# 32-column expert products and value projections beside the values, group ends at slot ends, sliced first weights

## The diff under test

Products and value projections become four matmuls of 32 columns each, into the same bank. In a slot they come right after values and row sums, ahead of the 128-column work. `mm_plan` fills all slots to one common level, leaves the first 22 slots of block 0 without products, and lets a group of 32 end only at the end of a slot. The first weights are loaded in slices of columns. Ahead of the first slot only 2 q, 4 k and 2 value pieces of block 0 are projected, through six banks; the other pieces and the gate logits move into slots of block 0. Loads of `wout` are issued one quarter at a time.

```diff
+PRO_QK = (0, 1, 8, 9, 10, 11)
+PRO_V = (0, 2)
+X0 = {0: (("qk", 12),), 1: (("qk", 13), ("v", 1)), 2: (("qk", 14), ("v", 3)),
+      3: (("qk", 15),), 4: (("qk", 2),), 5: (("qk", 3),), 6: (("qk", 4),),
+      33: (("qk", 5),), 34: (("qk", 6),), 35: (("qk", 7),), 36: (("gl", 0),)}
+M_FIRST = 22
...
+    cost = [slot_cost(i // SLOTS, i % SLOTS) for i in range(NB * SLOTS)]
+    for c in range(M_FIRST):
+        cost[c] = 1000.0
+    lo, hi = 0.0, 40.0
+    for _ in range(60):
+        lev = (lo + hi) / 2
+        if sum(max(0.0, lev - k) for k in cost) < 32 * NG:
+            lo = lev
+        else:
+            hi = lev
+    out, want, at = [], 0.0, 0
+    for k in cost:
+        out.append(at)
+        want += max(0.0, hi - k)
+        to = max(at, min(32 * NG, int(round(want))))
+        if to // 32 > at // 32:
+            to = (at // 32 + 1) * 32
+        at = to
+    out.append(32 * NG)
...
+        self.load_w(g, "wqT", 0, 0, 256, "wqa")
+        self.load_w(g, "wkT", 1, 0, 512, "wka")
+        self.load_w(g, "wvT", 2, 0, 512, "wva")
+        self.load_w(g, "wkT", 1, 512, 512, "wkb")
+        self.load_w(g, "wvT", 2, 512, 512, "wvb")
+        self.load_w(g, "wqT", 0, 256, 768, "wqb")
+        g.dma_start(
+            out=sb["wg"][:].rearrange("p (kt n) -> p kt n", kt=8),
+            in_=dram["wgT"].rearrange("(kt p) n -> p kt n", p=128)
+            ).then_inc(S["wg"], 16)
+        for h in range(4):
+            self.load_wout(g, 0, h)
...
-            if r % 16 == 4 and r // 16 + 1 < NU:
-                self.load_wout(g, r // 16 + 1)
+            if r % 16 in (4, 6, 8, 10) and r // 16 + 1 < NU:
+                self.load_wout(g, r // 16 + 1, (r % 16 - 4) // 2)
...
+    def pe_pro(self, pe):
+        S, xt = self.S, self.xt(0)
+        last = None
+        for th in range(2):
+            pe.wait_ge(S["xn"], th + 1)
+            for kt in range(8):
+                last = pe.transpose(
+                    self.s0b[:, th * 1024 + kt * 128:
+                             th * 1024 + (kt + 1) * 128],
+                    self.xn(0, th)[:, kt * 128:(kt + 1) * 128],
+                    self.sb["ident"][:])
+            last.then_inc(S["pro_full"], 1)
+        pe.wait_ge(S["xt"], 2)
+        n = 2
+        for i in PRO_QK:
+            pe.wait_ge(S["wqa" if i < 8 else "wka"], 16)
+            if n >= 6:
+                pe.wait_ge(S["pro_free"], n - 5)
+            bank = self.BK[PRO_BANK[n % 6]]
+            for kt in range(8):
+                last = pe.matmul(bank[:, 0:256],
+                                 self.wslice(i // 8, kt, (i % 8) * 128, 128),
+                                 xt[:, kt, :], start=(kt == 0),
+                                 stop=(kt == 7))
+            last.then_inc(S["pro_full"], 1)
+            n += 1
+        pe.wait_ge(S["wva"], 16)
+        for i in PRO_V:
+            pe.wait_ge(S["pro_free"], n - 5)
+            bank = self.BK[PRO_BANK[n % 6]]
+            for kt in range(8):
+                last = pe.matmul(bank[:, 0:512],
+                                 xt[:, kt, (i // 2) * 128:(i // 2 + 1) * 128],
+                                 self.wslice(2, kt, (i % 2) * 512, 512),
+                                 start=(kt == 0), stop=(kt == 7))
+            last.then_inc(S["pro_full"], 1)
+            n += 1
+        pe.wait_ge(S["pro_free"], N_PRO)
...
-            last = pe.matmul(self.BK["F1"][:, 0:512],
-                             xt[:, kt, th * 128:(th + 1) * 128],
-                             self.wslice(2, kt, dc * 512, 512),
-                             start=(kt == 0), stop=(kt == 7))
+            for r in range(0, 128, 32):
+                x0 = th * 128 + r
+                last = pe.matmul(self.BK["F1"][r:r + 32, 0:512],
+                                 xt[:, kt, x0:x0 + 32],
+                                 self.wslice(2, kt, dc * 512, 512),
+                                 start=(kt == 0), stop=(kt == 7))
...
-        mm = pe.matmul(self.BK["F0"][:, 0:512], self.AR[:, a:a + 128],
-                       self.AR[:, w:w + 512], start=(kt == 0),
-                       stop=(kt == 31))
+        mm = None
+        for r in range(0, 128, 32):
+            mm = pe.matmul(self.BK["F0"][r:r + 32, 0:512],
+                           self.AR[:, a + r:a + r + 32],
+                           self.AR[:, w:w + 512], start=(kt == 0),
+                           stop=(kt == 31))
...
     def pe_slot(self, pe, b, c):
+
+        for j in range(MMS[b * SLOTS + c], MMS[b * SLOTS + c + 1]):
+            self.pe_mm(pe, j)
+        if b + 1 < NB and c in S_V:
+            self.pe_v(pe, b + 1, S_V.index(c))
         if c % 8 == S_OTR and 8 * b + c // 8 >= 1:
             self.pe_otr(pe, 8 * b + c // 8 - 1)
+        if b == 0:
+            for what, i in X0.get(c, ()):
+                if what == "qk":
+                    pe.wait_ge(self.S["wqb" if i < 8 else "wkb"], 16)
+                    self.pe_qk(pe, 0, i)
+                elif what == "v":
+                    pe.wait_ge(self.S["wvb"], 16)
+                    self.pe_v(pe, 0, i)
+                else:
+                    self.pe_gl(pe, 0)
         if b + 1 < NB:
             if c in S_LNTR:
                 self.pe_lntr(pe, b + 1, S_LNTR.index(c))
@@ -544,42 +642,29 @@
                 self.pe_gl(pe, b + 1)
             if c in S_QK:
                 self.pe_qk(pe, b + 1, S_QK.index(c))
-            if c in S_V:
-                self.pe_v(pe, b + 1, S_V.index(c))
-        for j in range(MMS[b * SLOTS + c], MMS[b * SLOTS + c + 1]):
-            self.pe_mm(pe, j)
```

More of the change, by code:

```diff
@@ L51 @@
 NG = 8 * NU
+PRO_QK = (0, 1, 8, 9, 10, 11)
[4 more added lines that the diff above has]
+M_FIRST = 22
 def slot_cost(b, c):
     cost = 0.0
+    if b == 0:
+        for what, i in X0.get(c, ()):
+            cost += {"qk": 4.0, "v": 8.0, "gl": 2.0}[what]
     if c % 8 == S_OTR:
@@ L88, in f1_items @@
     n, at = 0, {}
[L89 to L99, removed]
     for b in range(NB):
@@ L104, in f1_items @@
                 n += 1
+            if b == 0:
+                for what, i in X0.get(c, ()):
+                    at[(what, 0, i) if what != "gl" else (what, 0)] = n
+                    n += 1
             if b + 1 < NB:
@@ L123 @@
 F1 = f1_items()
+PRO_BANK = ("S0a", "S0b", "S1a", "S1b", "F0", "F1")
+N_PRO = 2 + len(PRO_QK) + len(PRO_V)
 N_OTR = 4
@@ L133 @@
 SEMS = (
-    "init", "ident", "wq", "wk", "wv", "wg", "x0", "x1",
+    "init", "ident", "wqa", "wqb", "wka", "wkb", "wva", "wvb", "wg", "x0", "x1",
     "wout0", "wout1", "win0", "win1", "win2", "win3",
-    "var", "rstd", "xn", "xt", "xts0", "xts1", "st", "exp", "av", "oev",
+    "pro_full", "pro_free", "var", "rstd", "xn", "xt", "xts0", "xts1", "st", "exp", "av", "oev",
     "f0_full", "f0_free", "f1_full", "f1_free", "mst0", "mst1",
@@ L158, in __init__ @@
         self.f1b = psb["F1"]
+        self.s0b = psb["S0"]
     def vb(self, b):
@@ L205, in acc, with load_wout @@
         return self.sb["ARF"][:, o:o + 1024]
-    def load_wout(self, g, u):
+    def load_wout(self, g, u, h):
         e, jc = u // 2, u % 2
-        if u >= 2:
+        if u >= 2 and h == 0:
             g.wait_ge(self.S["f0_full"], 8 * (u - 1))
         src = self.dram["wout"][e, jc]
[L213 to L217, removed]
+        o = R_WOUT + (u % 2) * 16384 + h * 4096
+        g.dma_start(out=self.AR[:, o:o + 4096],
+                    in_=src[:, h * 4096:(h + 1) * 4096]
+                    ).then_inc(self.S["wout%d" % (u % 2)], 16)
     def load_win(self, g, r):
@@ L227, in load_win, with load_w @@
                     ).then_inc(self.S["win%d" % (r % 4)], 16)
+    def load_w(self, g, w, m, c0, n, sem):
+        src = self.dram[w].rearrange("(kt p) n -> p kt n", p=128)
+        o = R_W + m * 8192
+        dst = self.AR[:, o:o + 8192].rearrange("p (kt n) -> p kt n", kt=8)
+        g.dma_start(out=dst[:, :, c0:c0 + n], in_=src[:, :, c0:c0 + n]
+                    ).then_inc(self.S[sem], 16)
     def gpsimd(self, g):
@@ L323, in sync @@
         self.load_x(sy, 0)
+        sy.wait_ge(S["wva"], 16)
         self.load_x(sy, 1)
@@ L427, in pe_gl @@
         pe.wait_ge(S["xt"], 2 * b + 2)
+        if b <= 1:
+            pe.wait_ge(S["wg"], 16)
         last = None
@@ L535, in pe_z, with wait_block0 @@
         last.then_inc(S["av"], 2)
+    def wait_block0(self, pe, n, scores):
+        S, q, m = self.S, n // 16, (n % 16) // 2
+        if scores and q == 0 and m >= 4:
+            pe.wait_ge(S["f1_free"], F1["qk", 0, 8 + m] + 1)
+        if scores and n % 16 == 0 and 2 <= q < 8:
+            pe.wait_ge(S["f1_free"], F1["qk", 0, q] + 1)
+        if not scores and n == 8:
+            pe.wait_ge(S["f1_free"], F1["v", 0, 3] + 1)
     def pe_slot(self, pe, b, c):
+        for j in range(MMS[b * SLOTS + c], MMS[b * SLOTS + c + 1]):
+            self.pe_mm(pe, j)
+        if b + 1 < NB and c in S_V:
+            self.pe_v(pe, b + 1, S_V.index(c))
         if c % 8 == S_OTR and 8 * b + c // 8 >= 1:
```

(60 more changed lines are left out.)

## The computation

```python
xn = _layernorm(x, axis=-1)
x = x + attn(xn, Wq, Wk, Wv) + ffn(xn, w_gate, w_in, w_out)

# attn (16 heads, head size 64)
Q = (x @ Wq.T).reshape(H, b, s, dkh)
K = (x @ Wk.T).reshape(H, b, s, dkh)
V = (x @ Wv.T).reshape(H, b, s, dvh)
atten = softmax(einsum('hbqd,hbkd->hbqk', Q, K))
out = einsum('hbqk,hbkd->hbqd', atten, V).reshape(b, s, -1)
y = out + x
return (y - mean(y)) / sqrt(var(y) + EPS)      # over tokens and channels

# ffn (8 experts, top 2; no nonlinearity between the two products)
for e in range(E):
    h = xt @ w_in[e].T
    y = y + gates[:, e:e + 1] * (h @ w_out[e].T)
```

## Where the time went without the edit

| | |
|---|---|
| median of 3 runs | 3570.79 us (3422.11 to 3897.38) |
| profiled execution, its own time | 3437.25 us |
| its span, slowest core | 3435.0 us |
| spans of the 8 cores | 3401.3 to 3435.0 us |
| TensorE matmul busy | 3221.0 us (94%) |
| ScalarE busy | 2013.1 us (59%), of it 1984.3 us in 2,048 exponentials of 1021 ns |
| VectorE busy | 1059.0 us (31%) |
| eviction of a group of products (L720) | 690 ns |
| granted TensorE clock | 0.988 of full speed |

### One profiled run, no edit

One profiled execution on the slowest core, in us unless ns is written; L12 is line 12 of the kernel. 1 busy time (PEld: TensorE's weight loads), 2 busy tenths in 40 slices (PEclk: granted clock), 3 DMA queues, 4 the chain that ended last, 5 costly groups with the idle time before them and its releaser, 6 DMA issues.

```text
span 3435.0 us, 69844 instructions; the slowest of 8 cores (3401.3 to 3435.0 us)
## 1 busy us (share of the span) xinstructions
PE 3221.0 (94%) x26498; PEld 1211.4 (35%) x26498; DVE 1059.0 (31%) x2278; ACT 2013.1 (59%) x2100; POOL 178.1 (5%) x338
## 2 busy tenths in 40 slices
PE   4999999999999999999999999999999999999999
PEld 2333333333333333333333333333333333344444
DVE  2313223232314131313232232323231412255544
ACT  0566666766666666766676767676666668600000
POOL 1000000000000000000000000000000000000000
PEclk9899999999999999999999999999999999999999
DMA  9537262544435262626262625353444433511212
GB/s 173 101 44 128 44 116 59 96 85 73 99 70 116 56 130 47 133 43 129 44 124 43 120 51 100 64 91 83 77 83 75 87 70 69 170 65 62 71 59 98
DMA packets 93516, 296.05 MB, mean 86 GB/s; under 512 B 10256, under 2 KB 26640, under 8 KB 85008
## 3 DMA queue, kind: packets, MB, share of 16 engines
q0 software_dynamic: 50432, 207.69, 35.6%
q1 hardware_dynamic: 42768, 83.90, 7.3%
HBM read 465.67 MB, written 33.55 MB: 145 GB/s over the span
## 4 chain that ended last, share of the span: by engine, by line
PE 82%; DVE 10%; DMA 4%; issue 3%; DVEq 1%; ACT 0%; POOL 0%; SPq 0%; ACTq 0%; POOLq 0%
PE P_F L491 24%; PE P_O L521 13%; PE P_S L505 13%; PE P_S L610 10%; PE P_F L446 8%; PE P_O L532 5%; PE P_F L457 3%; DMA yd<-AR 3%; PE P_F L610 3%; DVE AR L720 2%; DVE AR L656 2%; DVE AR L657 1%; DVE AR L654 1%; DVE AR L655 1%; PE P_F L469 1%
## 5 line engine op out<-in xcount | busy, mean ns | idle before, releaser
L389 ACT ACTIVATE AR<-P_S 128x1024 bf16<-128x1024 f32 x2048 | 1984.3, 1021 | 972.0 <-PE P_S L507 970.3
L491 PE MATMUL P_F<-AR 128*128 128x512 bf16 x4096 | 1067.0, 382 | 100.4 <-DVE AR L720 100.2
L521 PE MATMUL P_O<-AR 128*32 128x512 bf16 x8192 | 636.7, 388 | 0.0
L505 PE MATMUL P_S<-AR 64*128 64x512 bf16 x2048 | 630.4, 385 | 3.9 <-ACT AR L389 3.7
L507 PE MATMUL P_S<-AR 64*128 64x512 bf16 x2048 | 631.4, 385 | 0.0
L491 PEld LDWEIGHTS P_F<-AR 128*128 128x128 bf16 x4096 | 341.5, 97 | 628.3 <-issue 376.0
L532 PE MATMUL P_O<-AR,onesb 128*32 128x512 bf16 x4096 | 402.1, 382 | 0.0
L610 PE MATMUL P_S<-AR 128*128 128x512 bf16 x1640 | 362.4, 379 | 1.3 <-DVE AR L720 1.3
L446 PE MATMUL P_F<-AR 128*128 128x256 bf16 x2048 | 282.9, 284 | 53.7 <-DVE AR L657 48.4
L682 DVE CAST AR<-P_O 128x512 bf16<-128x512 f32 x128 | 88.5, 692 | 700.5 <-PE P_O L532 700.1
L505 PEld LDWEIGHTS P_S<-AR 64*128 64x128 bf16 x2048 | 139.9, 94 | 455.1 <-issue 447.9
(11 more groups left out here) (70 smaller groups left out, 1185.3 us busy)
## 6 DMA issues: line engine op xcount, KB each, us to landing
AR<-win POOLq DMA_DIRECT2D x256, 512.0 KB, 7.9
AR<-wout POOLq DMA_DIRECT2D x64, 1024.0 KB, 27.1
AR<-xb SPq DMA_DIRECT2D x48, 512.0 KB, 15.5
md<-AR SPq DMA_DIRECT2D x128, 128.0 KB, 7.3
AR<-md SPq DMA_DIRECT2D x8, 2048.0 KB, 10.7
out<-AR SPq DMA_DIRECT2D x16, 512.0 KB, 2.6
xtd<-AR SPq DMA_DIRECT2D x8, 512.0 KB, 24.1
yd<-AR SPq DMA_DIRECT2D x16, 256.0 KB, 16.4
```

The source lines that it names most:

```text
L389: ac.activation(AR[:, o:o + 1024], self.pS[n % 2][:, 0:1024], AF.Exp, bias=-EXPS).then_inc(S["exp"], 1)
L491: mm = pe.matmul(self.BK["F0"][:, 0:512], self.AR[:, a:a + 128], self.AR[:, w:w + 512], start=(kt == 0), stop=(kt == 31))
L505: pe.matmul(self.pS[n % 2][:, 0:512], AR[0:64, k0:k0 + 128], AR[0:64, q0:q0 + 512], start=True, stop=True)
L521: pe.matmul(self.pO[j * 32:(j + 1) * 32, 0:512], vb[:, 2 * m + j // 2, th, (j % 2) * 32:(j % 2 + 1) * 32], AR[:, o + (j // 2) * 512:o + (j ...
```

## Measured

Faster: a run takes 3.6% less time than it did.

The changed kernel takes 3298.72 us (median of 4 runs, 3296.76 to 3301.32). Against the kernel before it is faster: ratio 0.9639, 95% interval 0.9616 to 0.9662. The runs of before that this ratio uses lie at 3422 us, so about 124 us went; 3570.79 us, the median given at the top, holds disturbed executions that the ratio leaves out. 3298.72 us lies inside the forecast range of 3175 to 3340 us, but the gain of 124 us falls well short of the 200 us forecast.

A forecast was written before the change was run, and what follows sets the result against it. The prediction took TensorE to set the pace between the first block's projections and the last stage. Its terms, 70 + 80 + 20 + 30 = 200 us off 3437 us, gave 3235 us, range 3175 to 3340 us.

The forecast's parts named there:

- Shape: 600 changes at 0.12 us, 70 us: TensorE's slots without 128-column work: 32-column products and values save one tile-shape change each, some 600 at 0.12 us, 70 us.
- Bank waits: 80 of 100.2 us: Products' bank: groups of 32 end with their slot, VectorE empties it during scores and values; 80 of 100.2 us go.
- Waits before the q and k projections: 20 us: TensorE before q and k projections: products placed ahead give each eviction more time; 20 of 48.4 us go.
- Start: 30 us: Kernel start: first scores near 37 us instead of 89.05 us; of those 52 us some come back, 30 us remain.
- Nothing is lost to ScalarE: Main part: TensorE sets the pace, 2.70 us a slot against ScalarE's two exponentials of 1.02 us; no loss charged.
- The base: Whole kernel: 3437 us taken as the time before the change, from which the 200 us were subtracted.
- The rival that I named: Long 32-column runs on TensorE: four taking 0.27 instead of 0.213 us would cost 260 us, about 3500 us; slower 0.05.

## Afterwards

### Why the prediction was right in direction and range, and wrong in size

The kernel became 124 us faster; I forecast 200. **The main cause of the gain** is that a group of 32 products, which fills one bank, now ends at the end of a slot. With groups ending inside slots again, which also makes the slots even, and VectorE emptying the bank first in its slot, the kernel took 3365.0 us instead of 3301.84 us, so this is worth about 63 us, from a single execution. TensorE's waits for the products' bank were 100.2 us before, 30.2 us after, and 121.4 us in that kernel, which is more than before the change, so the 63 us may be somewhat too much. The new start is worth 28 us (3329.91 us with the old one, on another chip; 36 us if each kernel is compared with the one before on its own chip) and the 32-column shape 25 us (3326.74 us with 128-column matmuls). The three make 116 of 124 us. Each was undone alone, so what they share isn't separated, and no run undoes the new order in the slot or the loads of `wout` by quarters.

Step by step. For the sizes I added up, on one core that became 114 us faster, the time between the starts of successive matmuls beyond what they stream.

- *Shape: 600 changes at 0.12 us, 70 us.* The count was right and the price nearly: 583 changes of 0.109 us stood in blocks 1 to 15 before, and the time spent in them fell from 63.6 to 10.0 us. That 32-column matmuls cost nothing while they run was right too, since 24 took the same 1.40 us as six wide ones. What failed is the step from there to the time: undone alone, the shape is worth 25 us. In the kernel with 128-column matmuls less time goes to waiting for ScalarE (49 instead of 60 us on the one core), and the step to the scores, counted from the first of four 32-column matmuls, is 11 ns longer than behind one of 128 columns. The Trainium skill, TensorEngine Tiling (Array Packing), Tiling Modes, Key Properties, says that a change of tiling mode drains TensorE; the trace agrees that such a change costs time, with 0.32 us from the row sums to 128-column products and 0.22 us to 32-column ones.
- *Bank waits: 80 of 100.2 us.* The row of waits fell by 70 us, and the account of the one core by 76 us. This term held. The reason given was that VectorE empties the bank while scores and values run; the kernel whose groups end inside slots, with its 121.4 us, bears it out.
- *Waits before the q and k projections: 20 us.* This failed. In blocks 1 to 15 hardly anything changed (63.9 to 62.1 us); the 11 us by which the row fell (48.4 to 37.4 us) come from the start, where those projections now use six banks. I had argued that products ahead of a projection give VectorE's four copies more time. But from one projection to the next lie one slot's scores, values and products in either order; this is argued from the order of the work, and no run tests it alone.
- *Start: 30 us.* The size was right, by offsetting parts and with luck. The first scores came at 29.96 us rather than 37 us, then TensorE was held up by slices still under way, the last time until 44.65 us; block 1 began 50.5 us sooner, with 88 products (18.8 us) left for later, which makes 32 us. The old start put back measured 28 us (36 us by the ratios). The 37 us rested on a misread row: 27.95 us is where the gate weights landed, not the 6 MB of the three matrices, the last of which landed at 53.3 us. The first scores didn't need them: the slices for them, 2.5 MB, were there at 25.40 us.
- *Nothing is lost to ScalarE.* This step cost the forecast most of its size. I compared a slot of 2.70 us with ScalarE's 2.04 us, the time of two exponentials, and charged nothing. On the one core the time beyond the plain steps to the scores rose from 10.7 to 68.5 us; in about 60 us of it an exponential was the last thing waited for, against 9 us before. Two things made most of it. First, the plan that ends groups with slots leaves slots of 1 to 3 products, most of them 1.7 to 2.0 us long, and a long slot afterwards doesn't give the time back, since the scores have only two buffers: 30.9 us. With nothing but the plan evened out the kernel took 3277.73 us, 24 us less. Second, once per block ScalarE waits for VectorE's statistics: 4.3 us became 23.2 us. The statistics hang on transposes that now stand behind the products, and so start 1.1 us later in their slot (2.38 instead of 1.30 us after its scores). With 128-column matmuls in the same places ScalarE still stood for 1.55 us there (median of 14 blocks; 0.66 us before, 1.65 us after), so the shape isn't the reason. The rest is read from the traces; no run put the transposes back.
- Not foreseen on the other side: the steps into and out of the gate logits and the attention transposes fell from 34.3 to 15.2 us. Of these 19 us, 11 us are waits for VectorE (6.2 and 6.9 us before, 1.9 us after), which the products ahead of them now cover. By this account the move of the transposes paid and cost about as much.
- *The base.* The 3437 us came from one profiled execution, whose slowest core had a granted clock of 0.988; other executions took 3422 us. Read from those, the same 200 us would have given 3222 us, further off.

On the one core the parts add up to its 114 us: 54 us of shape, 76 us at the bank, 2 us at the projections, 32 us of start and 19 us at the transposes, less 65 us in the steps to the scores and 4 us elsewhere.

The rival that I named, 32-column matmuls falling behind in long runs because each has its own weight load, did not occur: four start within about 10 ns and the next four follow 0.213 to 0.217 us later, with 16,384 weight loads in the place of 4,096.

### What to carry to other kernels

Compare a second engine with the shortest slot, not with a typical one, and count from the moment its input is ready: two exponentials of 1.02 us needed 2.5 us from the slot's first scores. Where work is cut at boundaries, spread what is left over the slots between them; that was worth 24 us here for a plan of a few lines. In a loop, ask of each piece of work that is moved which chain starts behind it: here the products ahead of the transposes covered 11 us of waits for VectorE and made ScalarE's wait for the statistics 1 us longer in every block. And shape changes that are saved can be worth less than their count when another engine stands close behind: about 54 us of them were worth 25 us.

### What the runs showed of the hardware that was not expected

Beyond the streaming time, the change from 32-column products to the 64-row scores takes 109 ns, that from 128-column products 98 ns. The 109 ns are counted from the first of four 32-column matmuls; the last of the four starts 10 ns behind it, and from that one it is 98.7 ns too (medians on one core). Four times as many weight loads made the time in which the products' weights load only 30% longer (341.5 to 443.1 us), and the stream of matmuls did not slow down for it. At the start TensorE ran at the lower of its two clock levels, 1.2 GHz: from 44 to 48 us the granted clock was 0.50, and the weight loads for the 32-column groups of the first value projection in the second slot stood 0.43 us apart:

```profile
45.03 0.18 PEld L527 LDWEIGHTS P_F<-AR 128*32 128x32 bf16 x4 [0.24 <-issue]
45.45 0.18 PEld L527 LDWEIGHTS P_F<-AR 128*32 128x32 bf16 x4 [0.24 <-issue]
```

That is twice the 0.213 us of later. TensorE had stood for 4.0 us for the weights just before, and the clock fell within that wait.
